# VectorE's order at the start of a graph transformer layer: column sums copied before the key comparisons, comparisons and places moved between the first heads

### Which function is being tuned?

```python
xn = layernorm(x)
# graph attention: the mask is a scatter of edge weights; the last of equal edges counts
mask = full((N, N), -inf).at[src, dst].set(softplus(w)[edge_type - 1])
out = softmax(q2 @ k2.T * scale + mask) @ v2

# linear attention, 16 heads of 64, 256 features for each head
qf = elu(q @ Wf.T) + 1.0
kf = elu(k @ Wf.T) + 1.0
kv = einsum('bshf,bshd->bhfd', kf, v)
out = einsum('bshf,bhfd->bshd', qf, kv) / (einsum('bshf,bhf->bsh', qf, kf.sum(1)) + 1e-6)

# experts: the router scores layernorm(x) with Wr
logits = layernorm(x) @ Wr + br
```

### What does the change do?

The copy of the column sums goes ahead of the first fourteen comparisons. Of the last six comparisons (42 to 47), which stood behind the first head's features, three go ahead of these features. The places go from behind the first head's features to behind the second's. No instruction is added or removed.

```diff
             lo(4)
-            repeats(0, 14)
             dve.wait_ge(csum_full, 1)
             dve.tensor_copy(small[:, 136:144], bank[5][:, 0:NE]).then_inc(csum_ready, 1)
+            repeats(0, 14)
             lo(6)
...
+                if h == 0:
+                    repeats(42, 45)
                 if h < H:
                     for i in range(4):
                         dst, src = feature(h, i)
...
                 if h == 0:
-                    repeats(42, CHUNKS)
+                    repeats(45, CHUNKS)
+                if h == 1:
                     places()
```

### What did one profiled run look like?

The page is one execution under the profiler, slowest core; times in us unless marked ns, Lnnn a source line. Parts: engine busy times, 40 slices in busy tenths (PEclk is TensorE's granted clock), DMA queues, the critical chain, the costliest instruction groups (busy, mean ns, idle before and its releaser), DMA issues.

```text
span 998.2 us, 14516 instructions
## 1 busy us (share of the span) xinstructions
PE 960.4 (96%) x5033; PEld 825.2 (83%) x5033; DVE 724.1 (73%) x934; ACT 636.2 (64%) x826; POOL 188.8 (19%) x179
## 2 busy tenths in 40 slices
PE   4998999999999999999998999999999999999898
PEld 4898999988999999788887777878787888888685
DVE  7777787873344466777746887988888888888687
ACT  4347868633332346998825687877877777777572
POOL 5002535352222221433211100000000000000022
PEclk9999999999999999999998999999999999999999
DMA  8731333246766686342041999999999999999986
GB/s 305 267 143 51 102 89 104 88 127 190 199 194 194 192 264 180 103 138 85 1 175 63 357 382 370 384 389 361 386 357 363 380 387 358 368 381 375 348 309 222
DMA packets 142791, 242.84 MB, mean 243 GB/s; under 512 B 8540, under 2 KB 49772, under 8 KB 140052
## 3 DMA queue, kind: packets, MB, share of 16 engines
q1 hardware_dynamic: 135780, 225.91, 66.0%
q0 software_dynamic: 4048, 11.92, 3.3%
q10 hardware_dynamic: 2912, 4.34, 1.2%
HBM read 210.89 MB, written 31.26 MB: 243 GB/s over the span
## 4 chain that ended last, share of the span: by engine, by line
PE 80%; ACT 6%; DVE 6%; DMA 3%; issue 2%; POOL 1%; SPq 1%; DVEq 0%; ACTq 0%; POOLq 0%
PE bank L1327 37%; PE bank L998 6%; PE bank L1000 6%; PE bank L999 6%; PE bank L1012 4%; PE bank L1014 4%; PE bank L1013 4%; PE bank L1208 3%; PE bank L1079 2%; DVE wlo L1402 2%; ACT dense L769 2%; PE bank L1314 1%; PE bank L1222 1%; PE bank L1234 1%; ACT dense L767 1%
## 5 line engine op out<-in xcount | busy, mean ns | idle before, releaser
L1672 DVE TENSOR_TENSOR wlo<-raw,whi 128x2048 fp32r<-128x2048 f32 x72 | 164.7, 2289 | 29.4 <-ACT whi L897 29.1
L897 ACT ACTIVATE whi<-raw 128x2048 fp32r<-128x2048 f32 x72 | 137.9, 1916 | 39.0 <-DMA raw<-in_wffn 16.3
L897 ACT ACTIVATE a_all<-raw 128x2048 fp32r<-128x2048 f32 x72 | 137.9, 1916 | 37.1 <-DMA raw<-in_wffn 20.3
L1402 DVE TENSOR_TENSOR wlo<-raw,whi 128x1024 fp32r<-128x1024 f32 (+1 forms) x72 | 107.6, 1499 | 63.2 <-ACT whi L680 62.8
L680 ACT ACTIVATE whi<-raw 128x1024 fp32r<-128x1024 f32 (+1 forms) x72 | 89.1, 1243 | 75.5 <-PE bank L1014 41.0
L998 PE MATMUL bank<-a_all,whi 128*128 128x384 f32 x320 | 108.0, 337 | 1.0 <-DVE t_all L1536 1.0
L1672 DVE TENSOR_TENSOR t_all<-raw,a_all 128x2048 fp32r<-128x2048 f32 x36 | 82.5, 2292 | 35.8 <-ACT a_all L897 35.5
L1000 PE MATMUL bank<-a_all,wlo 128*128 128x384 f32 x320 | 107.1, 335 | 0.0
L999 PE MATMUL bank<-a_all,whi 128*128 128x384 f32 x320 | 107.0, 334 | 0.0
L1327 PE MATMUL bank<-a_all,xg 128*128 128x512 f32 x360 | 105.2, 406 | 1.2 <-DVE t_all L1672 1.2
L1327 PE MATMUL bank<-whi,t_all 128*128 128x512 f32 x288 | 100.4, 410 | 0.0
(11 more groups left out here) (277 smaller groups left out, 1992.6 us busy)
## 6 DMA issues: line engine op xcount, KB each, us to landing
raw<-in_wffn SPq DMA_DIRECT2D x144, 512.0 KB
raw<-in_wffn SPq DMA_DIRECT2D x72, 1024.0 KB
raw<-in_wall SPq DMA_DIRECT2D x28, 1024.0 KB
raw<-in_wall SPq DMA_DIRECT2D x32, 512.0 KB
yrows<-zero SPq DMA_DIRECT2D x24, 512.0 KB, 7.2
y_rows<-zero SPq DMA_DIRECT2D x8, 1024.0 KB, 8.8
dense<-yrows SPq DMA_DIRECT2D x8, 512.0 KB, 7.7
y_rows<-dense ACTq DMA_DIRECT2D x16, 256.0 KB, 5.5
```

The costliest lines, as they stand in the source:

```text
L897: act.activation(hi_ring[u % RAW], raw[:, u % RAW, :], ACT.Copy).then_inc(hi_done, 2)
L1402: dve.tensor_tensor(ring(wlo, k), part(k), ring(whi, k).bitcast(F32), ALU.subtract).then_inc(lo_done, width(k))
L1672: dve.tensor_tensor(lo_ring[u % RAW], raw[:, u % RAW, :], hi_ring[u % RAW].bitcast(F32), ALU.subtract)\
```

### What were the times without the change?

| what | value |
|---|---|
| time, median of 3 runs | 1003.95 us (1001.1 to 1006.41) |
| the profiled execution's own time / its span | 999.9 us / 998.2 us |
| busy share of TensorE / VectorE / ScalarE / GpSimd | 96% / 73% / 64% / 19% |
| mean granted TensorE clock | 0.995 |
| edge keys landed; first comparison begins | 34.56 us; 34.58 us |
| one comparison, from start to the next start | 0.40 us |
| TensorE begins piece 10, behind the first query's low part | 65.30 us |

### What was expected?

Between 34 and 84 us TensorE and VectorE were taken to set the pace in turns. The first gain of 1.29 us is spent, the second part leaves 1.0: 1003.95 - 1.0, about 1003.0 us, range 1000.0 to 1005.8.

### What happened to the run time?

The kernel needs nearly the same time, 0.24% less.

| | before | after |
|---|---|---|
| median of 20 runs, side by side | 1004.11 us (1001.10 to 1008.98) | 1001.31 us (999.34 to 1004.05) |
| ratio of the runs, 95% interval | | 0.9976 (0.9966 to 0.9987) |
| profiled execution's own time / span | 999.9 / 998.2 us | 999.74 / 998.0 us |
| mean granted TensorE clock of that execution | 0.995 | 0.993 |

The ratio means 2.4 us less, between 1.3 and 3.4. The two profiled executions differ by 0.2 us only, so their spans must not be used for the size: the one of before lay 4.2 us under its median, the one of after 1.6 us.

What follows compares the result with a forecast made beforehand.

Steps and rivals of the forecast that it cites:

- Step 1: At the column sums: with the copy first, TensorE goes on at about 39.25 us, minus 1.29 us.
- Step 2: First query's low part: VectorE some 2.95 us later, so TensorE waits and starts that piece 0.5 us later.
- Step 3: Ahead of the first feature: three comparisons (1.2 us) fit into the 1.78 us for which VectorE waits.
- Step 4: Between two heads' features: 2.15 us of work leaves; ScalarE's copy begins at about 82.2 instead of 83.38 us.
- Step 5: Through all later heads: some 1.0 us remains to the end; the places fall into VectorE's later idle time.

### Why the direction and the first 200 us were right, and the gain larger than forecast

The changed kernel took 1001.31 us against 1004.11, ratio 0.9976 (0.9966 to 0.9987), 2.4 us less. The forecast was a gain of 1.0 us; the direction was right, the size was less than half of the measured one and lies outside its interval (1.3 to 3.4 us). The forecast's range, 1000.0 to 1005.8 us, also held the time of the unchanged kernel, so it is the steps and not the time that test the mechanism.

The main cause is the second part, the three comparisons and the places taken from between the first two heads' features. With these moves alone the kernel took 1001.49 us, ratio 0.9975; with the copy of the column sums moved alone it took 1004.46 us, ratio 1.0006. In the traces, counted from the start of the column sums, ScalarE's copy of the first heads' features comes about 1.9 us earlier by the moves and 0.65 us later by the copy. In the changed kernel's trace ScalarE copies these features 1.19 us earlier, and the lead is the same at the last head's copy 116 us later.

- Step 1, the copy ahead of the comparisons frees TensorE of a wait of 1.29 us: right. The wait is gone. By the starts of the products it was worth 1.54 us (from 5.02 to 3.48 us behind the start of the sums).
- Step 2, VectorE then runs some 2.95 us late without catching up, TensorE waits for the first query's low part, and the piece of its products behind that part (piece 10) begins 0.5 us later than before: right. The wait is 1.58 us, and piece 10 begins 0.62 us later, counted from the sums. With the copy of the sums moved alone the first copy of features came 0.65 us later. The first part alone gains nothing: what it frees is paid back some 26 us later, at the next place where the same queue of VectorE is waited for.
- Step 3, three comparisons fit into VectorE's idle time ahead of the first feature: right. The first feature still waits for ScalarE, 0.87 us instead of 1.78.
- Step 4, without the other three and the places VectorE ends the second head's features close behind ScalarE, whose next copy begins at about 82.2 instead of 83.38 us: right. It began at 82.61 us in an execution that was 0.42 us late from the start, so at 82.19. Two small differences cancelled here: VectorE ended at 82.10 us on the same count where 81.9 was forecast, and ScalarE followed 0.09 us behind it where 0.3 was allowed.
- Step 5, some 1.0 us remains to the end and nothing else moves: this step was mis-sized. The lead of 1.19 us is carried through all heads, but the runs gained 2.4 us (1.7 ± 0.5 at equal mean clock). The forecast had no term for TensorE's clock, though the moves shorten an idle time of TensorE behind which the clock sometimes fell: its wait ahead of the first mixing products shrinks from 2.3 to 0.4 us. Three profiled kernels without the moves wait 2.2 to 2.3 us there: the kernel before, the one with the copy moved alone, and the one whose edge keys (which the comparisons need) come in two transfers. In the last two the granted clock fell to 0.50 for some 3 us behind the wait, and the way to the last head took 1.47 and 1.34 us longer; in the kernel before it did not fall. With the moves, in three traces, it did not fall there.
- What stays open is how much of the rest, about 1.2 us (2.4 less 1.19), comes through the clock. The runs with the moves have the higher mean clock (0.9921 against 0.9914), worth 0.6 us by 0.83 us for each 0.001. Yet the kernel before alone went from 0.9913 to 0.9921 between two sessions, and filling TensorE's wait with unread products did not raise its clock (0.9909 over 12 runs with them, 0.9921 over 23 without them in the same session); the clock also falls at other places, at 410 to 420 us in one profile and not in the other. Edge keys that land late and chance in the runs (the interval of the gain reaches down to 1.3 us) can make the remainder.

Another explanation was tried: that the edge keys mostly land later than in the one profile of before, so that the copy of the sums, which takes them off TensorE's path, gains more than it showed. In its full size, 1.4 us, it does not fit the kernel with the copy moved alone, which should then have gained 0.8 us and stood at +0.1 ± 0.6 us at equal mean clock. About half of it is not excluded. With the keys brought in by two transfers, the first early enough, the kernel before gained 2.2 ± 0.7 us at equal clock, where its trace shows 1.5; and in three traces of kernels with the copy first the keys landed 0.5 to 1.3 us behind the start of the sums, where the profile of before has them 1.0 us ahead. This bears on the size that is left over, not on the main cause: the moves gained as much without the copy.

### What carries over to other kernels?

Moving a short instruction ahead of a block in one engine's queue also moves that block behind an event it used to run ahead of: here the fourteen comparisons, which had begun 2.8 us ahead of the column sums' end (34.58 against 37.36 us), now begin behind it, and the 1.29 us of waiting come back as a wait of 1.58 us elsewhere. Look for the next place that waits for the same queue before counting the gain. Work that nobody waits for is best taken out of the stretch in which two engines hand the same data to and fro, and laid where its engine idles anyway: that was worth the 1.9 us here.

Compare profiles from an instruction ahead of the change, not from the span: eight executions of these kernels begin the same products at 35.5 to 38.8 us, and two runs of one kernel can differ by more than the change is worth. Take a wait from the starts of the products, too: here a wait shown as 1.29 us was worth 1.54.

### What was not expected of the hardware?

A wait of TensorE as short as 2.2 us was followed by some 3 us at half clock (0.50 from 91 to 94 us), and the way to the last head took 1.47 us longer; a wait of 2.27 us in another execution was followed by none. The mean granted clock of whole runs went from 0.986 to 0.996, and the time fell by 0.83 us for each 0.001 more, so most of the scatter between runs of one kernel (for the kernel before 999.24 to 1008.34 us) goes with it: 1.0 us is left where the runs of the kernel before scatter by 2.0 us (standard deviation).
